# First read of a two-layer gated cross-attention kernel: how the mask, the division and the turns of rows are done

### Which function is being tuned?

```python
def _L0_xattn_ref(hidden_states, memory_tokens, memory_mask):
    scale = 1.0 / sqrt(D)                       # D = 256
    scores = einsum('bsd,bmd->bsm', hidden_states, memory_tokens) * scale
    scores = where(memory_mask[:, None, :], scores, -1e30)
    attn = softmax(scores, axis=-1)
    readout = einsum('bsm,bmd->bsd', attn, memory_tokens)
    valid_b = any(memory_mask, axis=-1)
    return where(valid_b[:, None, None], readout, 0)

x = x + tanh(g_xattn[0]) * _L0_xattn_ref(_layernorm(x), ctx, mask)
x = x + tanh(g_ffn[0])   * _L0_ffn_ref(_layernorm(x), ...)
x = x + tanh(g_xattn[1]) * _L1_xattn_ref(_layernorm(x), ctx, ctx)
x = x + tanh(g_ffn[1])   * _L1_ffn_ref(_layernorm(x), ...)
```

### Which lines change?

The mask becomes an additive row, 0 or -1e30, made on VectorE and added to the scores in PSUM by a product with the identity; 1/sqrt(D) goes into a scaled copy of ctx; the exponential reads PSUM and sums its own rows; the probabilities are divided by their sum while still in rows, turned once, and multiplied by one gain that is the same in all rows. The rows of x and ctx are turned by transposes in place of products with the identity, and the order of some steps on TensorE, ScalarE and VectorE changes.

```diff
@@ gpsimd
-            pool.wait_ge(rstd_ready, 1)
-            pool.tensor_scalar(score_scale[:], rstd[:], float(D) ** -0.5, None, ALU.mult).then_inc(scale_ready, 1)
@@ tensor
             for k in range(KD):
-                m = nc.tensor.matmul(ps_o[1][:, k * P:(k + 1) * P], x_in_t[:, k, :], ident[:], start=k == 0,
-                                     stop=k == KD - 1)
+                m = nc.tensor.transpose(ps_o[1][:, k * P:(k + 1) * P], x_in_t[:, k, :], ident[:])
             m.then_inc(rows_turned, 1)
-            pe.wait_ge(second_in, 16)
+            pe.wait_ge(mask_ready, 1)
+            nc.tensor.matmul(ps_o[0][:, 0:S], ident[:], mask_add[:], start=True, stop=False)
+            pe.wait_ge(ctx_s_ready, 1)
             pe.wait_ge(xc_ready, 1)
             for k in range(KD):
-                m = nc.tensor.matmul(ps_o[0][:, 0:S], xc_t[:, k, :], ctx_t[:, k, :], start=k == 0, stop=k == KD - 1)
+                m = nc.tensor.matmul(ps_o[0][:, 0:S], xc_t[:, k, :], ctx_s[:, k, :], start=False, stop=k == KD - 1)
             m.then_inc(score0_done, 1)
+            for k in range(KD):
+                m = nc.tensor.transpose(ps_b[:, k * P:(k + 1) * P], ctx_t[:, k, :], ident[:])
+            m.then_inc(ctx_turned, 1)
             for k in range(KD):
                 m = nc.tensor.matmul(ps_m[:, 0:1], ctx_t[:, k, :], mean_of[:, 0:1], start=k == 0, stop=k == KD - 1)
             m.then_inc(ctx_mean_done, 1)
-            for k in range(KD):
-                m = nc.tensor.matmul(ps_a[:, k * P:(k + 1) * P], ctx_t[:, k, :], ident[:], start=k == 0,
-                                     stop=k == KD - 1)
-            m.then_inc(ctx_turned, 1)
...
             keep_warm(WARM_SOFTMAX0)
-            pe.wait_ge(probs_ready, 1)
-            nc.tensor.transpose(ps_b[:, 0:S], probs[:, 0:S], ident[:]).then_inc(probs_turned, 1)
-            pe.wait_ge(gain_ready, 1)
-            pe.wait_ge(ctx_low_ready, 1)
-            nc.tensor.transpose(ps_m[:, 0:S], row_gain[:].broadcast_to([P, P]), ident[:]).then_inc(gain_spread, 1)
+            pe.wait_ge(probs_n_ready, 1)
+            nc.tensor.transpose(ps_a[:, 0:S], probs_n[:], ident[:]).then_inc(probs_turned, 1)
@@ scalar
             act.wait_ge(second_in, 16)
+            nc.scalar.activation(ctx_s[:], ctx_t, ACT.Copy, scale=float(D) ** -0.5).then_inc(ctx_s_ready, 1)
             nc.scalar.activation(tanh_g[:], gains, ACT.Tanh).then_inc(gains_ready, 1)
-
+            act.wait_ge(max_ready, 1)
+            nc.scalar.activation(probs[:], ps_o[0][:, 0:S], ACT.Exp, bias=neg_max[:], scale=rstd[:],
+                                 accum_out=row_sum[:]).then_inc(probs_ready, 1)
             act.wait_ge(ctx_mean_done, 1)
             nc.scalar.activation(ctx_low[:], ps_m[:, 0:1], ACT.Copy, scale=-1.0).then_inc(ctx_low_ready, 1)
             act.wait_ge(ctx_low_ready, 1)
-            act.wait_ge(ctx_turned, 1)
-            nc.scalar.activation(ctx_c[:], ps_a[:, 0:D], ACT.Identity, bias=ctx_low[:]).then_inc(ctx_c_ready, 1)
-            act.wait_ge(max_ready, 1)
-            act.wait_ge(scale_ready, 1)
-            nc.scalar.activation(probs[:, 0:S], masked[:, 0:S], ACT.Exp, bias=neg_max[:], scale=score_scale[:]
-                                 ).then_inc(probs_ready, 1)
-            act.wait_ge(probs_turned, 1)
-            nc.scalar.activation(probs_t[:], ps_b[:, 0:S], ACT.Copy).then_inc(probs_t_ready, 1)
+            act.wait_ge(ctx_rows_ready, 1)
+            nc.scalar.activation(ctx_c[:], ps_b[:, 0:D], ACT.Identity, bias=ctx_low[:]).then_inc(ctx_c_ready, 1)
@@ vector
-            nc.vector.memset(masked[:, 0:S], NEG)
-            nc.vector.memset(masked[:, S:S + 1], LEAST_MAX)
-            nc.vector.memset(probs[:, S:S + 1], LEAST_SUM)
...
+            dve.wait_ge(second_in, 16)
+            link(nc.vector.tensor_reduce(any_kept[:], mask_sb, AX_X, ALU.max))
+            nc.vector.tensor_scalar(mask_add[:], mask_sb, any_kept[:], FAR, ALU.subtract, ALU.mult
+                                    ).then_inc(mask_ready, 1)
+            dve.wait_ge(gains_ready, 1)
+            link(nc.vector.tensor_tensor(read_gain[:], any_kept[:], tanh_g[:, 0:1], ALU.mult))
             dve.wait_ge(first_in, 16)
             dve.wait_ge(mean_done, 1)
             nc.vector.tensor_tensor(xc_t[:], x_in_t, ps_a[:, 0:S].unsqueeze(1).broadcast_to([P, KD, S]), ALU.subtract
                                     ).then_inc(xc_ready, 1)
             dve.wait_ge(rows_turned, 1)
             statistics(ps_o[1][:, 0:D])
-            dve.wait_ge(second_in, 16)
             dve.wait_ge(score0_done, 1)
-            link(nc.vector.copy_predicated(masked[:, 0:S], mask_sb, ps_o[0][:, 0:S]))
-            link(nc.vector.tensor_reduce(row_max[:], masked[:], AX_X, ALU.max))
+            link(nc.vector.tensor_reduce(row_max[:], ps_o[0][:, 0:S], AX_X, ALU.max))
             dve.wait_ge(rstd_ready, 1)
-            nc.vector.scalar_tensor_tensor(neg_max[:], row_max[:], -float(D) ** -0.5, rstd[:], ALU.mult, ALU.mult
-                                           ).then_inc(max_ready, 1)
-
-            dve.wait_ge(gains_ready, 1)
-            count_in(nc.vector.tensor_scalar(row_gate[:], row_max[:], LEAST_MAX, tanh_g[:, 0:1], ALU.is_gt, ALU.mult))
-            dve.wait_ge(ctx_c_ready, 1)
-            nc.vector.tensor_copy(ctx_rows[:], ps_a[:, 0:D]).then_inc(ctx_rows_ready, 1)
+            nc.vector.tensor_scalar(neg_max[:], row_max[:], -1.0, rstd[:], ALU.mult, ALU.mult).then_inc(max_ready, 1)
+            dve.wait_ge(ctx_turned, 1)
+            nc.vector.tensor_copy(ctx_rows[:], ps_b[:, 0:D]).then_inc(ctx_rows_ready, 1)
             dve.wait_ge(probs_ready, 1)
-            link(nc.vector.tensor_reduce(row_sum[:], probs[:], AX_X, ALU.add))
             link(nc.vector.reciprocal(row_inv[:], row_sum[:]))
-            nc.vector.tensor_tensor(row_gain[:], row_inv[:], row_gate[:], ALU.mult).then_inc(gain_ready, 1)
-
-
-
-            dve.wait_ge(probs_t_ready, 1)
-            dve.wait_ge(gain_spread, 1)
-            nc.vector.tensor_tensor(probs_g[:], probs_t[:], ps_m[:, 0:S], ALU.mult).then_inc(probs_g_ready, 1)
+            nc.vector.tensor_scalar(probs_n[:], probs[:], row_inv[:], None, ALU.mult).then_inc(probs_n_ready, 1)
+            dve.wait_ge(probs_turned, 1)
+            nc.vector.tensor_scalar(probs_g[:], ps_a[:, 0:S], read_gain[:], None, ALU.mult
+                                    ).then_inc(probs_g_ready, 1)
```

More of the change, by code:

```diff
@@ L20 @@
 EPS = 1e-5
-NEG = -1e30
-LEAST_MAX, LEAST_SUM = -1e29, 1e-30
+FAR = 1e30
 UNIT = 512
@@ L128, in flamingo_kernel @@
         rstd = sb("rstd", [P, 1])
-        masked = sb("masked", [P, S + 1])
+        mask_add = sb("mask_add", [P, S])
+        ctx_s = sb("ctx_s", [P, KD, S])
         zeros = nc.const_aps.tensor(0.0, (P, P), F32)
-        probs = sb("probs", [P, S + 1])
-        probs_t = sb("probs_t", [P, S])
+        probs = sb("probs", [P, S])
+        any_kept = sb("any_kept", [P, 1])
+        read_gain = sb("read_gain", [P, 1])
+        probs_n = sb("probs_n", [P, S])
         probs_g = sb("probs_g", [P, S])
-        score_scale = sb("score_scale", [P, 1])
         row_max = sb("row_max", [P, 1])
@@ L140, in flamingo_kernel @@
         row_inv = sb("row_inv", [P, 1])
-        row_gain = sb("row_gain", [P, 1])
-        row_gate = sb("row_gate", [P, 1])
         score1 = sb("score1", [P, KD, D])
@@ L184, in flamingo_kernel @@
         xn_ready = [sem(f"xn_ready{k}") for k in range(KD)]
-        rows_turned, ctx_turned, ctx_rows_ready, gain_ready, gain_spread, probs_g_ready = (
-            sem(n) for n in ("rows_turned", "ctx_turned", "ctx_rows_ready", "gain_ready", "gain_spread", "probs_g_ready"))
+        rows_turned, ctx_turned, ctx_rows_ready, mask_ready, ctx_s_ready, probs_g_ready = (
+            sem(n) for n in ("rows_turned", "ctx_turned", "ctx_rows_ready", "mask_ready", "ctx_s_ready", "probs_g_ready"))
         x_turned, x_kept, rstd_spread = (sem(n) for n in ("x_turned", "x_kept", "rstd_spread"))
@@ L191, in flamingo_kernel @@
             sem(n) for n in ("ctx_mean_done", "ctx_low_ready", "ctx_c_ready", "normal_ready"))
-        score0_done, max_ready, scale_ready, probs_ready, probs_turned, probs_t_ready, read0_done = (
-            sem(n) for n in ("score0_done", "max_ready", "scale_ready", "probs_ready", "probs_turned", "probs_t_ready", "read0_done"))
+        score0_done, max_ready, probs_ready, probs_n_ready, probs_turned, read0_done = (
+            sem(n) for n in ("score0_done", "max_ready", "probs_ready", "probs_n_ready", "probs_turned", "read0_done"))
         score1_done, score1_ready, read1_done = (sem(n) for n in ("score1_done", "score1_ready", "read1_done"))
```

### What did one profiled run look like?

How to read it: one execution, slowest core, us unless ns; L and a number is a source line. 1 busy time by engine, 2 the same in 40 slices (tenths; PEclk the granted TensorE clock), 3 DMA queues, 4 the chain that set the end, 5 groups by cost and what they waited for, 6 DMA issues and landing times.

```text
span 148.3 us, 2918 instructions; the slowest of 8 cores (147.6 to 148.3 us)
## 1 busy us (share of the span) xinstructions
PE 142.9 (96%) x1102; PEld 136.1 (92%) x1102; DVE 110.6 (75%) x197; ACT 92.1 (62%) x171; POOL 5.1 (3%) x15
## 2 busy tenths in 40 slices
PE   7979999999999999989999999999999999999992
PEld 8968999989999999977999999999999999999992
DVE  0356999778987777886689987766777776777762
ACT  3037966765856666657669976566666556666330
POOL 2011400000000000000100000000000000000000
PEclk9999999999999999999999999999999999999999
DMA  5999999999999999999999999999999999200001
GB/s 136 257 287 332 296 365 349 327 327 371 320 347 349 336 343 307 338 338 349 345 332 336 356 312 325 298 345 347 345 336 351 349 316 360 93 0 0 0 4 35
DMA packets 6509, 41.74 MB, mean 281 GB/s; under 512 B 728, under 2 KB 1248, under 8 KB 1760
## 3 DMA queue, kind: packets, MB, share of 16 engines
q1 hardware_dynamic: 6336, 41.36, 83.9%
q10 hardware_dynamic: 160, 0.20, 0.4%
HBM read 41.42 MB, written 0.13 MB: 280 GB/s over the span
## 4 chain that ended last, share of the span: by engine, by line
PE 95%; DVE 2%; ACT 1%; issue 1%; DVEq 0%; ACTq 0%
PE ps_up L296 46%; PE ps_o L335 14%; PE ps_o L337 7%; PE ps_o L324 6%; PE ps_o L326 6%; PE ps_o L325 5%; PE ps_up L264 3%; PE ps_up L310 2%; PE ps_m L358 1%; PE ps_up L443 1%; PE ps_o L376 1%; PE ps_a L372 1%; PE ps_o L382 1%; PE ps_up L433 0%; PE ps_up L407 0%
## 5 line engine op out<-in xcount | busy, mean ns | idle before, releaser
L296 PE MATMUL ps_up<-xt,weights_sb 128*128 128x128 f32 x592 | 71.9, 275 | 0.0
L296 PEld LDWEIGHTS ps_up<-xt,weights_sb 128*128 128x128 f32 x592 | 69.1, 192 | 0.9
L600 DVE TENSOR_TENSOR split<-weights_sb,split 128x1024 fp32r<-128x1024 f32 x38 | 46.3, 1219 | 0.0
L474 ACT ACTIVATE split<-weights_sb 128x1024 fp32r<-128x1024 f32 x38 | 40.2, 1062 | 0.9 <-DMA weights_sb<-in_w_pairs 0.9
L335 PE MATMUL ps_o<-split,hid_hi 128*128 128x512 f32 x84 | 32.0, 415 | 0.0
L610 DVE TENSOR_TENSOR hid_lo<-hid,hid_hi 128x512 fp32r<-128x512 f32 (+1 forms) x38 | 26.1, 686 | 1.0 <-ACT hid_hi L484 0.5
L496 ACT ACTIVATE hid<-ps_up,packed 128x128 f32<-128x128 f32 x60 | 17.2, 371 | 14.5 <-PE ps_up L296 14.5
L507 ACT ACTIVATE act_sb<-ps_up 128x512 f32<-128x512 f32 x21 | 12.6, 598 | 18.9 <-PE ps_up L296 18.9
L671 DVE TENSOR_TENSOR hid<-act_sb,comb_t 128x512 f32<-128x512 f32 x21 | 14.5, 692 | 12.6 <-ACT act_sb L507 12.6
L337 PE MATMUL ps_o<-split,hid_lo 128*128 128x256 f32 x84 | 23.5, 280 | 0.0
L324 PE MATMUL ps_o<-split,hid_hi 128*128 128x256 f32 x68 | 20.4, 300 | 0.0
(11 more groups left out here) (149 smaller groups left out, 85.2 us busy)
## 6 DMA issues: line engine op xcount, KB each, us to landing
weights_sb<-in_w_pairs SPq DMA_DIRECT2D x37, 1024.0 KB, 27.4
sh_up_sb<-in_w_sh_up SPq DMA_DIRECT2D x1, 768.0 KB, 28.9
weights_sb<-in_w_first SPq DMA_DIRECT2D x1, 512.0 KB, 5.9
weights_sb<-in_w_last SPq DMA_DIRECT2D x1, 512.0 KB, 22.2
sh_down_sb<-in_w_sh_down SPq DMA_DIRECT2D x1, 384.0 KB, 27.6
packed<-in_pack ACTq DMA_DIRECT2D x1, 190.0 KB, 3.1
packed<-in_pack SPq DMA_DIRECT2D x1, 128.0 KB, 2.9
out_x<-x_rows SPq DMA_DIRECT2D x1, 128.0 KB, 1.7
```

What stands on the lines that cost most here:

```text
L296: m = nc.tensor.matmul(dst[:, c * S:(c + 1) * S], up_of(v)[:, k, c * P:(c + 1) * P], (xr_t if v == 0 else xt)[:, k, :], start=k == 0, stop ...
L474: nc.scalar.activation(split[:, v % SPLIT_SLOTS, 0, :], down_of(v), ACT.Copy).then_inc(w_hi, 1)
L600: nc.vector.tensor_tensor(split[:, slot, 1, :], down_of(v), split[:, slot, 0, :].bitcast(F32), ALU.subtract).then_inc(w_lo, 1)
```

### How long did it take before?

| what | value |
|---|---|
| median of 3 runs | 150.26 us |
| the profiled execution's own time | 150.06 us |
| its span, slowest core (all cores 147.6 to 148.3) | 148.3 us |
| TensorE products busy (PE) | 142.9 us, 96% of the span |
| VectorE (DVE) / ScalarE (ACT) / GpSimd (POOL) busy | 110.6 / 92.1 / 5.1 us |
| share of PE in the chain that ended last | 95% (DVE 2%, ACT 1%, issue 1%) |
| granted TensorE clock in all 40 slices | 9 of tenths or more |
| DMA | 41.74 MB, busy near full until slice 34 of 40 |

### What was expected?

The prediction took TensorE as the bound, 95% of the chain of waits. The read would come 0.75 to 0.95 us earlier, counted as 0.8, most of it lasting to the end: 149.45 us, range 148.9 to 150.5.

### Did it help?

The edit hardly moved the run time (-0.46%).

The changed kernel takes 149.68 us (median of 10 runs), the kernel before 150.20 us beside it; the ratio is 0.9954, 95% interval 0.9937 to 0.9972, which is 0.69 us less by the ratio and 0.52 us less by the medians. In this and all later comparisons a few disturbed executions are left out, here those of 152.6 us (one core at a lower granted clock) and 171.0 us (four cores). The same file measured again later, with the kernel before beside it, gave 149.14 against 150.20 us, ratio 0.9926 (0.9909 to 0.9943), 1.1 us less.

The account below looks back on a forecast made before the run.

Parts of the forecast that it names:

- The exponential ahead of the centred ctx: ScalarE's queue after the scores: exponential waited behind centred ctx until 8.43 us; put first, it starts from 7.72 us.
- The forecast of 0.75 to 0.95 us: Read (L407) after the softmax: comes at 9.5 to 9.7 us in place of 10.45; counted as 0.8 us.
- Up to the scores nothing moves.: Start on TensorE: transposes should halve x's 0.85 us turn, but the mask's product fills the place; scores wait for centred x.
- The way to slower: Transposes keep TensorE slow longer; queue ahead of softmax and first expert unit stretch 1 to 2 us, about 151.0; slower 0.14.
- Once the experts' products begin they run without a pause: TensorE behind the read: no pauses in the experts' products, so what arrives earlier at the read moves everything behind it.
- most of the gain lasts: Downstream to the kernel's end: DMA is close, but ScalarE idles over 1 us, so most of the 0.8 us should last.
- the wrong wait: Weight split at 64.96 us: already waited 0.88 us for its pair, with over 1 us of ScalarE idling after it.

### Why was the prediction right, and which of its steps were not?

**The outcome.** 149.45 us was forecast, 149.68 measured. The main cause is the one forecast: the first read starts earlier, and TensorE's products behind it move up. From centred x to the read it is 3.95 us on every core after the change; before, it was 4.64 us on most cores and up to 4.94 on those whose products still ran at half pace in the scores. 0.69 us is the size of it. But that the total was met so closely is in part luck: two terms were missing from the sum, and they have opposite signs, about 0.25 us that came from moved tiles and what late weights cost the slowest core. That the ratio of the times (0.9954) also makes 0.69 us is a coincidence for the same reason.

**The exponential ahead of the centred ctx.** The prediction read from the timeline that the exponential stood in ScalarE's queue behind the centred ctx. This was right, and on cores with fast products it is the largest part: the kernel before with only the new order (the exponential first on ScalarE, and VectorE's copy of the ctx rows no longer waiting for the centred ctx) had 4.24 us from centred x to the read on three cores, 0.40 us less. All of it lies ahead of the exponential; from there to the read it stayed at 2.03 us. On the five cores whose turn of x ran at half pace the order alone left 4.56 to 4.62 us, in four of them less than 0.1 us under the 4.65 that such a core had before: there the root of the variance, done at 7.63 us, held the exponential.

**Mask, division and one turn in place of two.** The other 0.29 us on cores with fast products. Up to the exponential another 0.16 us goes (from centred x 2.62 us before, 2.21 with the order alone, 2.05 after the change), and from the exponential to the read 0.13 us (2.02 us, then 1.89). Which of these parts brings how much was not separated.

**The size on the slowest core.** The forecast of 0.75 to 0.95 us was priced from core 5 of the kernel before, whose products ran at half pace until about 7 us: there the read was 4.94 us behind centred x, while six of the eight cores had 4.64 or 4.65. The step that failed is to take one core's start as the kernel's: about 0.3 of the 0.98 us between the two pages is this luck. For a core with such a start the price was about right: the second measurement of the changed kernel has two, at 4.04 and 4.07 us in place of 4.87 and 4.94, 0.83 to 0.87 us less. The granted clock stands at 1.00 for the whole start in these records, so the pace is read from the products: 0.85 us for four, or 0.21 each, against 0.45, or 0.11 each, close to the ratio of the two levels 1.2 and 2.4 GHz. The Trainium skill, "TensorE: Matmul & The Clock Gate", section "What's actually happening", says that the same kernel shows different numbers of slow products from run to run; here the traces agree, with the change between about 4.2 and 7.2 us.

**"Up to the scores nothing moves."** The prediction let the transposes gain nothing, as the mask's product fills the place and the scores wait for centred x. True for the scores, and not for the statistics of x. They start at 5.86 us in place of 6.26, and the root on GpSimd, which the exponential needs in both kernels, ends at 7.22 in place of 7.63. After the change the exponential waits for that root on five of the eight cores; on the other three the row maximum ends level with it. This is all that the transposes bring, and only on cores with a slow start: with products in their place the path was 3.96 us on fast cores, 4.38 on two slow ones and 4.10 between. On slow cores that is up to 0.43 us, the largest part there. The step that failed is to look at the scores alone: the turn of x also feeds the statistics.

**The way to slower, transposes that keep TensorE at half pace for some microseconds more.** It did not happen. With transposes or with products, some cores reached the fast pace only in the scores, near 7 us. The Trainium skill, "TensorE: Matmul & The Clock Gate", section "PE-mode transpose", says that transposes do not count as activity the way products do; by that the changed kernel would turn fast later, and no run here shows it: four instructions less, among products, left no mark that stands out from the scatter of the cores.

**"Once the experts' products begin they run without a pause", and most of the gain lasts.** This step failed on single cores, and the slowest core is the time. A unit of the first layer's expert products takes 3.22 us and 1 MB of weights, which is 326 GB/s, and the loads deliver some 300 to 370 GB/s in nearly all slices: they are hardly ahead. The earlier read did not bring the loads earlier: the down weights of the shared expert landed at 61.5 to 63.3 us on the eight cores, before the change at 61.3 to 62.2. In the profiled execution ScalarE of core 7 waited 2.34 us for them; their split stands on VectorE ahead of the last sum of the first layer, so the second layer's shared products began at 70.59 us, later than on the same core before the change (70.35), though its read was 0.69 us earlier. Core 7 gained nothing and set the time: its load landed 2.0 us later than before, more than an earlier read asks of it, and why is open. The other seven cores began them 0.49 to 1.04 us earlier, three of them after losing 0.4 to 0.6 us to such waits. The prediction had looked at the wrong wait, that of the next weight split at 65 us, and found enough idle time behind it; the one that counts stands a step ahead of it. On a chip where these waits stayed at or below 1.3 us the same kernel was 1.1 us faster (0.9926). On one where the kernel before takes 151.2 us, with 1 MB of weights left out of both kernels, the mean of the cores kept 0.63 us of the change, the slowest core 0.18 us, and the median times were both 150.39 us. The Trainium skill, "DMA: Bandwidth & Descriptors", section "Measured (HBM→SBUF, 128 partitions, SWDGE, issued from GpSimd)", puts a core's share at about 358 GB/s when both cores of a memory domain stream. By that share 1 MB takes an estimated 2.9 us, just under the 3.22 us of a unit. The trace has a little less: 336 GB/s in the mean from the third to the 34th of the profile's 40 slices, by which 1 MB takes 3.1 us.

**A term that nobody had in the sum: where the tiles lie.** The change replaces small tiles by others, and the weight tiles behind them move by 928 bytes. A unit then takes 3.182 in place of 3.191 us in the second layer and 3.220 in place of 3.227 in the first. From the read to the first shared product this is 60.10 in place of 60.20 us, and over 18 units of the second layer 0.16 us: about 0.25 us together. With 96 unused bytes the changed kernel went back to 3.191, and with 928 unused bytes the kernel before went to 3.182, no instruction changed. So of the 0.89 us that the mean of the cores gained in the second measurement, roughly a quarter has nothing to do with the attention.

**What stays open.** Why those bytes matter (which tile, and which alignment) was not separated. The kernel before with the new order alone measured 1.0052 although its read was up to 0.40 us earlier. Its profile shows the first shared product 1.05 us late in the mean of the cores, enough to cover the gain, and half of its timed executions had one core at a mean granted clock near 0.988 that ended about 2 us behind, against 4 of 28 for the kernel before; whether late weights bring these drops more often was not tested. The changed kernel had such a core in 2 of 14 executions where the kernel before had none in 17, too few to tell. And the cost of the late weights in time was never isolated, as the attempt to relieve the loads brought a wait of its own: with four pairs loaded for 16 partitions only, the rate sank to 105 GB/s for a slice, TensorE stood for 2.2 us and then worked at a granted clock down to 0.50, and the time rose by 1.6% (1.4% with the kernel before so cut).

### What carries over to other kernels?

- When a time is set by the slowest of several cores, compare the path core by core between two events of the kernel, not two pages: here one page against the other says 0.98 us where the path on six of eight cores says 0.69.
- Ahead of pricing a shorter start, look at how far the loads are ahead of their use everywhere behind it. Where demand (326 GB/s) is near supply, an earlier start turns into waits on the core served last, and the first wait in the queue, not the nearest one in the list, is the one to check.
- In an in-order queue, put the link of the critical chain first: putting the exponential ahead of the centred ctx, with the copy that depended on it, was 0.40 of 0.69 us on cores with a fast start. Check which link ends last on every core: where only the turn of x was slow, the same order brought less than 0.1 us and the transposes up to 0.43. And a kernel whose product loop dominates should be measured with its tiles shifted by some bytes before a small gain is put down to the change itself.

### What did the runs show of the hardware that was not expected?

- Shifting SBUF tiles by 928 bytes, an odd multiple of 32, shortens a unit of back-to-back float32 products by 0.009 us in 3.19 (0.3%), the same on every chip of this study; a shift of 1024 bytes does not.
- Four loads of 128 KB onto 16 partitions, in place of four of 1 MB onto 128, made the time longer: the rate fell to 105 and 126 GB/s in two slices of 3.8 us, and a product waited 2.2 us for its pair.
- After TensorE had stood still for 2.2 us in the middle of the kernel, its granted clock fell to 0.50 a little later, in both profiles that hold such a stand: at 50 to 54 us with the four pairs cut, at 68 to 72 us with the turns by products. On the first, 16 products took 3.65 us in place of 1.95.
- Chips differ at this demand for weights: the same kernel before took 150.20, 151.07 and 151.17 us, and the second and third scattered by 2 us where the first stayed within 0.25.
